# Neighbour-code matmuls on the two halves of the array, four blocks to one eviction

**Trace summary.** The page is one execution under the profiler, slowest core; times in us unless marked ns, Lnnn a source line. Parts: engine busy times, 40 slices in busy tenths (PEclk is TensorE's granted clock), DMA queues, the critical chain, the costliest instruction groups (busy, mean ns, idle before and its releaser), DMA issues.

```text
span 674.6 us, 13528 instructions
## 1 busy us (share of the span) xinstructions
PE 593.7 (88%) x4419; PEld 415.6 (62%) x4419; DVE 602.7 (89%) x713; ACT 562.9 (83%) x1194; POOL 405.0 (60%) x561
## 2 busy tenths in 40 slices
PE   4799899988999999999999999999999999999874
PEld 3466566665666666666666666666666666666653
DVE  2798799987999999999999999999999999999974
ACT  4798888888988888989888889988888899888830
POOL 3487689774556776555567655555676555557611
PEclk9697799997999999999999999999999999999965
DMA  7442020000000000000000000000000000000000
GB/s 233 170 146 83 24 79 10 24 25 25 17 17 17 24 25 25 24 24 17 9 25 25 24 26 25 20 20 10 24 24 25 24 25 18 10 3 5 5 5 8
DMA packets 20120, 23.13 MB, mean 34 GB/s; under 512 B 3412, under 2 KB 11732, under 8 KB 20052
## 3 DMA queue, kind: packets, MB, share of 16 engines
q1 hardware_dynamic: 20052, 22.26, 10.2%
HBM read 20.15 MB, written 2.10 MB: 33 GB/s over the span
## 4 chain that ended last, share of the span: by engine, by line
PE 41%; ACT 36%; issue 10%; DVE 7%; ACTq 0%; POOL 0%; POOLq 0%; DVEq 0%
ACT hot L489 15%; PE ps_main L393 11%; PE ps_a L362 9%; PE ps_hot L349 7%; ACT tableT L495 6%; DVE acc L636 6%; ACT parts L523 3%; PE ps_b L418 3%; PE ps_b L414 3%; PE ps_b L415 3%; ACT acc L529 2%; ACT uv L503 2%; PE ps_a L343 2%; ACT adjT L469 2%; PE ps_b L336 2%
## 5 line engine op out<-in xcount | busy, mean ns | idle before, releaser
L636 DVE TENSOR_TENSOR acc<-ps_main,acc 128x1024 f32<-128x1024 f32 x384 | 468.9, 1221 | 46.4 <-PE ps_main L393 31.5
L489 ACT ACTIVATE hot<-ps_hot,hot_bias 128x512 fp32r<-128x512 f32 x416 | 284.9, 698 | 8.2 <-PE ps_hot L349 8.0
L393 PE MATMUL ps_main<-hot,tableT 64*128 64x256 f32 x1664 | 214.9, 338 | 15.0 <-DVE acc L636 13.5
L393 PEld LDWEIGHTS ps_main<-hot,tableT 64*128 64x128 f32 x1664 | 128.0, 191 | 101.6 <-issue 54.4
L495 ACT ACTIVATE tableT<-ps_a 128x512 fp32r<-128x512 f32 (+1 forms) x224 | 126.8, 566 | 62.1 <-PE ps_a L362 54.9
L349 PE MATMUL ps_hot<-mask,sign 128*128 128x256 bf16 x832 | 168.0, 285 | 8.0 <-ACT hot L489 5.6
L810 POOL TENSOR_TENSOR result<-y_out,rstd 128x128 f32<-128x128 f32 x32 | 26.2, 820 | 199.6 <-DVE rstd L653 199.6
L362 PE MATMUL ps_a<-ident_r,parts 128*128 128x128 f32 x832 | 111.5, 256 | 37.4 <-ACT tableT L495 23.8
L792 POOL TENSOR_TENSOR parts<-table,parts 128x832 fp32r<-128x832 f32 x64 | 129.3, 2034 | 19.0 <-ACT parts L523 18.6
L362 PEld LDWEIGHTS ps_a<-ident_r,parts 128*128 128x128 f32 x832 | 84.4, 142 | 82.5 <-issue 77.6
L626 DVE TENSOR_TENSOR table<-table,ps_b 128x52 f32<-128x52 f32 (+2 forms) x192 | 82.7, 432 | 15.8 <-PE ps_b L336 15.5
(11 more groups left out here) (85 smaller groups left out, 620.5 us busy)
## 6 DMA issues: line engine op xcount, KB each, us to landing
adj_in<-in_adj_dram SPq DMA_DIRECT2D x32, 256.0 KB, 2.5
adj_all<-in_adj_dram SPq DMA_DIRECT2D x8, 1024.0 KB, 5.3
x_in<-in_x_dram SPq DMA_DIRECT2D x32, 64.0 KB, 1.7
out_dram<-result SPq DMA_DIRECT2D x32, 64.0 KB, 1.7
sign_f<-in_sign_dram SPq DMA_DIRECT2D x1, 832.0 KB, 4.5
w_ms<-in_L_gnn_W_post_dram SPq DMA_DIRECT2D x2, 48.0 KB
w_mx<-in_L_gnn_W_post_dram SPq DMA_DIRECT2D x2, 48.0 KB
w_fold<-in_L_gnn_W_post_dram SPq DMA_DIRECT2D x2, 48.0 KB
```

The costliest lines, as they stand in the source:

```text
L393: last = pe.matmul(ps_main[(c + f) % 2][:, j, r % 2, :], tableT[c % 2][rows, r, :], hot[c % 2][rows, r, :], start=True, stop=True)
L489: nc.scalar.activation(hot[c % 2][:, 2 * f:2 * f + 2, :], ps_hot[(c + f) % 2][:], ACT.Relu, bias=hot_bias[:, 0:1]).then_inc(s_hot, 1)
L636: nc.vector.tensor_tensor(a, ps_main[(c + r) % 2][:], a, ALU.max).then_inc(s_acc, 1)
```

**Old kernel.**

- median of 3 runs: 675.2 us (673.47 to 675.41)
- profiled execution: 676.39 us
- span in the profile: 674.6 us
- TensorE (PE) busy: 593.7 us, 88%
- VectorE (DVE) busy: 602.7 us, 89%
- ScalarE (ACT) busy: 562.9 us, 83%
- GpSimd (POOL) busy: 405.0 us, 60%
- chain that ended last: PE 41%, ACT 36%, issue 10%, DVE 7%

**Reference program.**

```python
# x (32, 256, 64), adj (32, 256, 256) of zeros and ones with a unit diagonal
h_mod = concat(x_i, x_j) @ W_pre + b_pre            # for every pair of nodes i, j
deg   = adj.sum(-1)
s1    = einsum('bnm,bnmd->bnd', adj, h_mod)         # mean = s1 / deg
s2    = einsum('bnm,bnmd->bnd', adj, h_mod * h_mod) # std = sqrt(relu(s2 / deg - mean^2) + 1e-5)
mx    = max(where(adj > 0, h_mod, -1e9), axis=2)
mn    = min(where(adj > 0, h_mod,  1e9), axis=2)
m     = concat(mean, mx, mn, std)
m_all = concat(m, m * log(deg + 1) / 4.86, m * 4.86 / log(deg + 1))
out   = layernorm(x + concat(x, m_all) @ W_post + b_post)
```

**Modification.** The 128 nodes of a half are also 128 partitions. Blocks 0 to 5 of a half use only partitions 0 to 63, blocks 7 to 12 only 64 to 127, and block 6 both. The hot matmuls of a pure block contract over its 64 partitions, in pairs, one on either half of the array, into different banks of one `ps_hot` of two banks (there were two of one bank). A fill is four such blocks, or the two mixed ones; there are seven fills, in the even slots. ScalarE evicts 1024 columns in one instruction (512 for the mixed fill). The blocks lie in `hot` in the order of the fills. In its slot the fill's matmuls and its eviction stand directly behind the look-up (ScalarE: behind the start of `acc`), ahead of the other work of that slot, where they used to follow the table transposes and their copy.

```diff
+Q = P // 2
+PURE = Q // K // TILES
+MIXED = PURE // 2
+HOTS = PURE + 1
+def hot_fill(n):
+    if n == MIXED:
+        return [(t, 0, RH * t + PURE, PURE, slice(0, P), t) for t in range(H)]
+    t, i = divmod(2 * (n - (n > MIXED)), PURE)
+    return [(a, k, RH * t + (PURE + 1) * a + i + k, (PURE + 1) * a + i + k, slice(Q * a, Q * a + Q), t)
+            for k in range(2) for a in range(2)]
+def hot_places():
+    place, made = {}, {}
+    for n in range(HOTS):
+        for _, _, r, _, _, _ in sorted(hot_fill(n)):
+            place[r], made[r] = len(place), n
+    return place, made
+PLACE, MADE = hot_places()
...
-        ps_hot = [ctx.enter_context(nc.psum_tensor(f"ps_hot{i}", [P, 2, N], F32)) for i in range(2)]
+        ps_hot = ctx.enter_context(nc.psum_tensor("ps_hot", [P, 2, 2, N], F32))
...
-            def hot_rows(b, c, f):
-                wait(pe, s_hot, FILLS * b + f - 1)
-                for r in range(2 * f, 2 * f + 2):
-                    last = pe.matmul(ps_hot[(c + f) % 2][:, r % 2, :], sign[:, r % RH, :], mask[c % 2][:, r // RH, :],
+            def hot_rows(b, c, n):
+                wait(pe, s_hot, HOTS * b + n)
+                for bank, k, _, i, rows, t in hot_fill(n):
+                    last = pe.matmul(ps_hot[:, bank, k, :], sign[rows, i, :], mask[c % 2][rows, t, :],
                                      start=True, stop=True)
...
-                wait(pe, s_hot, FILLS * b + f + 1)
+                pe.wait_ge(s_hot, HOTS * b + max(MADE[r] for r in range(2 * f + 2)) + 1)
...
-                                         hot[c % 2][rows, r, :], start=True, stop=True)
+                                         hot[c % 2][rows, PLACE[r], :], start=True, stop=True)
...
                     if "M" in has:
                         look_up(m, c - 2, f)
+                    if "Q" in has and f == 0:
+                        wait(pe, s_mask, s)
+                    if "Q" in has and f % 2 == 0:
+                        hot_rows(q, c - 1, f // 2)
                     if "M" in has and f == 0:
                         ms_transposes(m, c - 2, has)
                     if "P" in has and f == 6:
                         q_rows(p, c)
                     if "Q" in has and f in T_SLOTS:
                         table_transposes(q, c - 1, T_SLOTS.index(f), has)
-                    if "Q" in has and f == 0:
-                        wait(pe, s_mask, s)
-                    if "Q" in has:
-                        hot_rows(q, c - 1, f)
...
-            def hot_copy(b, c, f):
-                wait(act, s_hot_ps, FILLS * b + f + 1)
-                if f == 0:
+            def hot_copy(b, c, n):
+                wait(act, s_hot_ps, HOTS * b + n + 1)
+                if n == 0:
                     wait(act, s_round, FILLS * (b - 1))
-                nc.scalar.activation(hot[c % 2][:, 2 * f:2 * f + 2, :], ps_hot[(c + f) % 2][:], ACT.Relu,
+                places = sorted(PLACE[r] for _, _, r, _, _, _ in hot_fill(n))
+                to = hot[c % 2][:, places[0]:places[-1] + 1, :].rearrange("p (a k) n -> p a k n", a=2)
+                nc.scalar.activation(to, ps_hot[:, :, 0:len(places) // 2, :], ACT.Relu,
                                      bias=hot_bias[:, 0:1]).then_inc(s_hot, 1)
...
                         msT_copy(m, c - 2)
+                    if "Q" in has and f % 2 == 0:
+                        hot_copy(q, c - 1, f // 2)
                     if "P" in has and f == 0:
                         adjT_copy(p, c)
...
                         tableT_copy(q, c - 1, T_SLOTS.index(f))
-                    if "Q" in has:
-                        hot_copy(q, c - 1, f)
```

More of the change, by code:

```diff
@@ L51 @@
 FILLS = R // 2
+Q = P // 2
+PURE = Q // K // TILES
+MIXED = PURE // 2
+HOTS = PURE + 1
+assert K * TILES * (PURE + 1) >= Q and RH == 2 * PURE + 1
 TFILLS = -(-R // 4)
@@ L763, in neighbours @@
                 wait(pool, s_adjT, b + 1)
-                wait(pool, s_hot_ps, FILLS * (b - 1))
+                wait(pool, s_hot_ps, HOTS * (b - 1))
                 pool.sem_inc(s_go_mask, 1)
```

**Forecast.** The prediction took a periodic step of 20.6 us, VectorE busiest at 19.45. Loop 0.85 plus table copy 0.5 less 0.65 made about 0.7 us, 0.4 reaching the period; times 31 steps, 12 us: 687 us, range 661 to 702.

**After the run.** The edit cost 13.1% of the run time.

The changed kernel takes 763.1 us (median of 4 runs, 757.0 to 765.9) against 674.3 (672.4 to 675.4) before: ratio 1.131, interval 1.123 to 1.138. The prediction said 687, at most 702.

A forecast was written before the change was run, and what follows sets the result against it.

The forecast's parts named there:

- The relief of TensorE: Look-ups and hot matmuls on TensorE: halves run side by side, about 1.2 us a step less work.
- only 0.45 of it shortens the path: TensorE's crowded slots: of the 1.2 us a step saved there, some 0.45 us shortens the path.
- The size of the large eviction: ScalarE's hot copy of 1024 columns: 0.68 + 0.43 = 1.11 us; all evictions 7.3 us a step instead of 8.8.
- The loop through the single transpose buffer: Slots 6 to 11, buffer ps_a: two slots take about 3.15 us instead of 2.56, 0.85 us net over these slots.
- forecast "slower": Whole kernel: the change makes it slower, chance 0.62, against 0.30 for faster and 0.08 for within 0.3%.
- What slots 3 to 6 give back: Slots 3 to 6: 0.65 us given back, against 0.5 us more for slot 6's table copy behind its hot copy.
- How much of that reaches the period: Of about 0.7 us worse at the accumulator's start, perhaps 0.4 reaches the period; over 31 steps 12 us.
- The step: Period in which one batch element enters: 20.6 us, with VectorE busy 19.45, ScalarE 18.43 and TensorE 18.78.
- The way to a faster kernel: Rival: VectorE's pace of about 1.5 us a slot hides the longer loop, giving 661 us; chance of faster 0.30.
- its hole of 0.77 us: VectorE's one visible wait, for a look-up behind TensorE's crowded slots; in the faster case it shrinks by 0.45 us.

**Why the prediction was wrong.**

The prediction was 687 us (661 to 702), slower by 12 us. Measured were 763.1 us, slower by 88.8. The direction was right and the size was not.

**The main cause is TensorE's clock, and the prediction has no term for it.** Its sum was made of durations at full clock only. In the changed kernel the granted clock is 0.796 on average against 0.954 before: it stands at 1.2 GHz for 8 to 9 us of each step of 22 us. With 512 matmuls added to the changed kernel, in the slots in which TensorE pauses, the clock was 0.952 and the time 699.9 us. So at least about 63 of the 88.8 us are the price of the clock. That is a lower bound, since the added matmuls cost something themselves (about 4 us in the kernel before: 679.0 against 675.1). The rhythm did not change with them: where both kernels have the full clock, from the table copy of slot 6 to that of slot 10, they take 5.93 and 5.95 us. The difference of 2.07 us a step, 64 us over 31 steps, lies in the stretches with the low clock.

**Why the clock fell.** The change takes work away from TensorE in two ways. Its hot matmuls run in pairs on the halves of the array, four of them in 0.39 us where four of full height take 0.61. And between table copies it now waits 0.73 us at a time for a copy that stands behind one of ScalarE's evictions of 1.11 us (its waits for table copies are 54.1 us in all, before 23.8). I had thought of neither as a danger, and in the experiments I first took the waits alone for the cause. That theory fell. The kernel before, with nothing changed but 64 rows in place of 128 in 22 of 26 hot matmuls, took 900 to 923 us at clocks of 0.61 to 0.64, although order and columns were those of before. The other way round, the changed kernel with full-height matmuls, waits and all, had 0.916, and with its half-height pairs issued twice 0.924. In the middle of the kernel (400 to 600 us) it was 0.98 in both, against 0.81 as changed and 1.00 before. So most of the fall needs what the half rows took away. The rest, a step at a lower clock every third to fifth time, comes with the new order even at full height; that it is the waits in it is likely, but no run shows it by itself. Any of three additions (more rows, the pairs twice, more look-ups) brought most of the clock back. The halves alone in pairs, with the old fills, were not tried: a fill would then lie in both banks, and TensorE would write to a bank while ScalarE reads it.

The Trainium skill ("TensorE: Matmul & The Clock Gate", Part 1) says that a monitor sets the clock by how busy TensorE has lately been. Read as the profile's busy share, this does not fit here: in the kernel before with 64 rows TensorE is shown as busy for 29.94 of 29.94 us, at half clock throughout. The measurement decides; the share of busy time in the profile does not tell whether the clock is safe.

**Why giving the clock back by full height does not give the time back.** The kernel with full height had the clock at 1.00 in most late steps and still needed 21.2 us for each; the one with more look-ups needed 20.12 at full clock, before 19.38. Four full-height matmuls take 0.22 us longer, and ScalarE waits for them before most of the evictions: the way from slot 7's table copy to slot 8's is 1.99 us with full height and 1.69 on halves, it is 0.30 longer again from slot 9's to slot 10's and from slot 11's to the start of the accumulator, and 0.18 longer ahead of slot 6. That is the 1.1 us. The prediction was right that the halves run side by side (0.39 against 0.61 us). The Trainium skill ("TensorE: Matmul & The Clock Gate", Part 3) says that matmuls in different row groups of the array run at the same time. The trace agrees. The relief of TensorE was put at 1.2 us a step, and six fills at 0.22 are 1.3; that only 0.45 of it shortens the path was too low in the new order, where these runs show 1.1. But these 1.1 us a step, 34 us in all, are less than the 63 that the clock takes.

**The size of the large eviction** was put at 1.11 us, from 0.68 and the difference of two copies. It took 1.11 us in the trace: right.

**The loop through the single transpose buffer** was the mechanism on which the forecast "slower" rested. A table copy stands between each slot's transposes and the next, and with a large eviction ahead of every second one two slots would take 3.15 us instead of 2.56, 0.85 net to the end of the step. It is there but smaller: at full clock (with the look-ups added) it took 9.53 us from slot 6's table copy to the start of the accumulator, against 9.01, so 0.52 longer. The 2.56 was mis-sized too. From slot 7's table copy to slot 9's, where the square sums lie, it took 3.12 us already before and takes 2.97 now; from slot 9's to slot 11's it went from 2.39 to 2.79.

**What slots 3 to 6 give back** was put at 0.65 us less 0.5 for the table copy that now stands behind its hot copy, a gain of 0.15. Measured at full clock, the way from the start of the accumulator to that table copy became 0.23 us longer, 10.60 against 10.37. The table copy of slot 6 was delayed as foreseen (1.97 us after its look-up against 1.44), and less was given back before it.

**How much of that reaches the period** was put at 0.4 of 0.7 us, for 12 us in all. The two parts measured above make up the whole step, which grew from 19.38 to 20.12 us at full clock, by 0.74. Of that 0.16 is what the added look-ups cost in the kernel before, so 0.58 is left for the new order where the prediction had 0.4, and 20.9 us in total where it had 12. The term had the right sign and a little more than half its size; that its parts also add up to 0.7 is in part luck, since one was put at 0.85 and measured 0.52 and the other was put at a gain of 0.15 and measured a loss of 0.23.

**The step** was taken as 20.6 us. It was 19.38; the stretch that was read held more than one step, and the busy times read from it (18.78 to 19.45 us) are too long as well: 17.76 us for TensorE, 18.23 for VectorE and 17.21 for ScalarE. VectorE's spare time is 1.15 us either way, so this changes little in the sum, but a period should be read from one marker instruction to its next.

**The way to a faster kernel**, 661 us because VectorE's own pace hides the longer loop and its hole of 0.77 us shrinks, did not come about: VectorE's waits for look-ups grew from 31.5 to 140.5 us, and even at full clock (699.9 us) they were 69.9.

The place of the hot work, ahead of the table copies, is a side matter: with it put back, and all else as changed, the kernel took 746.9 us at clocks of 0.805 to 0.835.

**What to carry to other kernels.**

Before taking matmul work away from TensorE in a kernel whose other engines wait for it, look at the granted clock: a kernel that runs at 1.00 may be close to losing it, and less work can then cost more time (here about 63 us of a loss of 88.8). Half the rows in use was enough to lose it in one kernel (clock 0.636), and half rows together with new pauses lost it in another (0.796), so a matmul over 64 rows is not a free replacement for one over 128, and the busy share doesn't warn of it. To find out what a low clock costs, give TensorE superfluous matmuls in its pauses, and the same ones to the kernel before as a control: one pair of runs splits the loss into clock and schedule.

**What the runs showed of the hardware.**

A kernel in which 22 of 26 of one kind of matmul used half the rows, with all else unchanged, fell from a clock of 0.975 to 0.636 and went from 672.9 us to more than 900. While at half clock TensorE was shown as busy without a gap (29.94 of 29.94 us) and stayed there for two steps on end. The same half-height matmuls in pairs, issued twice, went with a clock of 0.924, against 0.796 issued once. The opposite was as surprising: 512 superfluous matmuls made a kernel 63.2 us faster.
